# Steps of a seven-product matrix multiplication interleaved at their borders, with the first product passed between PSUM banks by VectorE

**Trace summary.** How to read it: one execution, slowest core, us unless ns; L and a number is a source line. 1 busy time by engine, 2 the same in 40 slices (tenths; PEclk the granted TensorE clock), 3 DMA queues, 4 the chain that set the end, 5 groups by cost and what they waited for, 6 DMA issues and landing times.

```text
span 1135.1 us, 15989 instructions; the slowest of 8 cores (1129.8 to 1135.1 us)
## 1 busy us (share of the span) xinstructions
PE 1089.2 (96%) x5024; PEld 487.4 (43%) x5024; DVE 570.8 (50%) x1265; ACT 357.2 (31%) x634; POOL 292.3 (26%) x269
## 2 busy tenths in 40 slices
PE   3999999999999999999999989999999998999997
PEld 2444444444444444444444434334443433444443
DVE  5277600345555555555555685666556663233333
ACT  4434343212222222222222235445555444111111
POOL 4000001001111111111111347776777776000000
PEclk9999999999999999999999999999999999999999
DMA  9988798633333333333444732262222229442321
GB/s 205 204 190 208 161 185 146 113 57 84 84 88 89 84 89 88 86 85 86 96 90 93 134 47 38 38 94 38 38 38 38 38 38 141 138 143 80 112 93 56
DMA packets 172514, 112.21 MB, mean 99 GB/s; under 512 B 146704, under 2 KB 148752, under 8 KB 172432
## 3 DMA queue, kind: packets, MB, share of 16 engines
q1 hardware_dynamic: 151680, 64.77, 25.2%
q0 software_dynamic: 19456, 41.96, 20.2%
q10 hardware_dynamic: 1296, 4.46, 1.2%
HBM read 83.89 MB, written 16.78 MB: 89 GB/s over the span
## 4 chain that ended last, share of the span: by engine, by line
PE 84%; issue 5%; POOL 4%; DVE 3%; ACT 2%; DMA 1%; POOLq 0%; ACTq 0%; DVEq 0%
PE ps L597 19%; PE ps L578 19%; PE ps L693 15%; PE ps L561 13%; PE ps L686 12%; POOL tmp L493 2%; PE ps L548 2%; DVE h_act L1146 2%; PE ps L628 1%; PE ps L636 1%; POOL tmp L498 1%; DMA xs<-x 1%; POOL wdT L422 1%; PE ps L682 1%; ACT tmp L814 1%
## 5 line engine op out<-in xcount | busy, mean ns | idle before, releaser
L578 PE MATMUL ps<-s_FM,eT 128*128 128x512 bf16 x1024 | 223.6, 379 | 0.0
L597 PE MATMUL ps<-s_tok,pT 128*128 128x512 bf16 x1024 | 223.5, 379 | 0.0
L693 PE MATMUL ps<-wdT,h_act 128*128 128x512 bf16 x768 | 165.9, 379 | 0.0
L578 PEld LDWEIGHTS ps<-s_FM,eT 128*128 128x128 bf16 x1024 | 100.3, 98 | 120.7
L597 PEld LDWEIGHTS ps<-s_tok,pT 128*128 128x128 bf16 x1024 | 100.1, 98 | 120.9
L784 ACT ACTIVATE S_sb<-S_sb,nmx 128x1024 bf16<-128x1024 f32 x64 | 72.7, 1136 | 215.9 <-DVE nmx L990 215.9
L981 DVE TENSOR_SCALAR_CACHE_REDUCE S_sb<-ps 128x1024 f32<-128x1024 f32 x64 | 78.3, 1223 | 71.5 <-PE ps L578 67.8
L693 PEld LDWEIGHTS ps<-wdT,h_act 128*128 128x128 bf16 x768 | 75.1, 98 | 90.6
L561 PE MATMUL ps<-xnT,wspT_sb 128*128 128x512 bf16 x448 | 97.3, 379 | 0.0
L686 PE MATMUL ps<-xn2T,wraw 128*128 128x512 bf16 x352 | 81.7, 378 | 9.9 <-ACT tmp L814 9.8
L686 PE MATMUL ps<-u_x,wraw 128*128 128x512 bf16 x352 | 83.1, 379 | 7.4 <-DVE tmp L1157 7.1
(11 more groups left out here) (107 smaller groups left out, 1097.9 us busy)
## 6 DMA issues: line engine op xcount, KB each, us to landing
xs<-x SPq DMA_DIRECT2D x24, 512.0 KB, 5.6
xr<-x POOLq DMA_DIRECT2D x16, 512.0 KB, 5.5
x_sc<-xr POOLq DMA_DIRECT2D x16, 512.0 KB, 3.0
x1b<-x_sc SPq DMA_DIRECT2D x16, 512.0 KB, 4.3
out<-ob SPq DMA_DIRECT2D x15, 512.0 KB, 4.1
wraw<-wg POOLq DMA_DIRECT2D x24, 256.0 KB, 6.9
wraw<-wu POOLq DMA_DIRECT2D x24, 256.0 KB, 7.8
wdT<-wdT POOLq DMA_DIRECT2D x24, 256.0 KB, 10.0
```

The lines of the kernel that those rows point to most:

```text
L578: mm = pe.matmul(bank(2 * slot + half), e_t[:, j, cols], s_FM[:, j, m0:m0 + 512], start=(j == 0), stop=(j == KC - 1))
L597: mm = pe.matmul(bank(pv_bank(t) + nb), pT[:, m, :], s_tok[:, m, nb * 512:(nb + 1) * 512], start=(m == 0), stop=(m == NT - 1))
L693: return pe.matmul(bank(2 * (t % 4) + nb), h_act[:, c, t * P:(t + 1) * P], wdT[c][:, nb * 512:(nb + 1) * 512], start=(c == 0), stop=(c == ...
```

**Starting point.**

| profiled execution before | |
|---|---|
| device time | 1136.68 us |
| span of the slowest core | 1135.1 us (all cores 1129.8 to 1135.1) |
| granted TensorE clock, mean of a core | 0.995 to 0.999 |
| PE busy | 1089.2 us (96%), 5024 matmuls |
| DVE busy | 570.8 us (50%) |
| ACT busy | 357.2 us (31%) |
| POOL busy | 292.3 us (26%) |
| PE waits for ACT copies at L814, in the steps | 9.8 us in 12 waits |
| PE waits for DVE subtractions at L1157, in the steps | 7.1 us in 19 waits |

**Computes.**

```python
# x: (4, 4096, 1024) f32; W_spin, W_global, W_J: 1024 x 1024 f32
# w_gate, w_up: (3072, 1024) int32; w_down: (1024, 3072) int32, values -127..127
def attn(x):
    s = einsum('bni,oi->bno', x, W_spin) + b_spin
    g = einsum('bmd,od->bmo', mean(s, axis=1, keepdims=True), W_global)
    e = einsum('bnd,od->bno', s, W_J)
    a = softmax(einsum('bnd,bmd->bnm', e, s) / sqrt(1024))
    return tanh(beta * (s + g + einsum('bnm,bmd->bnd', a, s)))

def ffn(x):                      # weights are scaled by 1/127
    h = silu(x @ w_gate.T / 127) * (x @ w_up.T / 127)
    return h @ w_down.T / 127

x = x + layernorm(attn(layernorm(x)))
x = x + layernorm(ffn(layernorm(x)))
```

**Change tried.** TensorE's list of products becomes one list over all steps. A step now begins with product 4 instead of 1, and its products 4 and 1 stand between products 7 and 6 of the step before. Product 4 is copied out of its bank by ScalarE; product 1 is then added in the bank, and VectorE writes the difference (the bank less the copy), which is product 1, into the second bank. ScalarE's copies from bank to bank and two of its four kinds of copies to SBUF go, and one of GpSimd's two operations for gate and for up. Three sums of x for the first half of the tokens are computed earlier, during the attention, and the others in another order. The weights of the down projection are loaded by pairs of chunks, and the first four token tiles go through chunks 0 to 11 and then through 12 to 23, where before tiles 0 and 1 went through all 24 chunks together and tiles 2 and 3 followed.

```diff
+PRODUCTS = [(0, 4, 0), (0, 4, 1), (0, 1, 0), (0, 1, 1)]
+for it_ in range(N_STEP):
+    PRODUCTS += [(it_, m_, gu_) for m_ in (3, 5, 2) for gu_ in range(2)]
+    for m_, next_m_ in ((7, 4), (6, 1)):
+        for gu_ in range(2):
+            if it_ + 1 < N_STEP:
+                PRODUCTS.append((it_ + 1, next_m_, gu_))
+            PRODUCTS.append((it_, m_, gu_))
...
             # GpSimd, in a step
                 for gu in range(2):
-                    gp.wait_ge(a_cp, 8 * it + 5 + 2 * gu)
-                    gp.tensor_tensor(out=t_14[gu][:], in0=t_14[gu][:],
-                                     in1=t_m1[gu][:], op=ALU.subtract
-                                     ).then_inc(l_e, 1)
-                    gp.wait_ge(a_cp, 8 * it + 6 + 2 * gu)
-                    gp.wait_ge(l_e, 4 * it + 2 * gu + 1)
+                    gp.wait_ge(a_cp, 4 * it + 3 + gu)
                     gp.tensor_tensor(out=t_13[gu][:], in0=t_13[gu][:],
-                                     in1=t_14[gu][:], op=ALU.add
+                                     in1=t_4[gu][:], op=ALU.add
                                      ).then_inc(l_e, 1)
...
             # TensorE, waits of a product
+                if m == 4:
...
+                elif m == 1:
+                    pe.wait_ge(a_cp, 4 * it + 1 + gu)
+                    pe.wait_ge(l_ws, 3 * p_ - 2)
+                elif m == 3:
+                    pe.wait_ge(v_w, 2 * it + 1 + gu)
+                elif m == 5:
+                    pe.wait_ge(v_ws, 2 * p_)
+                elif m == 2:
+                    pe.wait_ge(a_cp, 4 * it + 3 + gu)
+                elif m == 7:
+                    pe.wait_ge(v_c, 4 * it + 1 + gu)
+                    pe.wait_ge(l_ws, 3 * p_ - 1)
+                else:
+                    pe.wait_ge(v_c, 4 * it + 3 + gu)
+                    pe.wait_ge(l_ws, 3 * p_)
...
             # TensorE, down projection
+            for t in range(4):
...
+                down(t, range(HC // 2))
+            for t in range(4):
+                down(t, range(HC // 2, HC))
+            for t in range(4, NQ):
+                pe.wait_ge(v_o, t - 3)
+                down(t, range(HC))
...
             # ScalarE
+            def m4_copy(it, gu):
+                s.wait_ge(p_m, product_done(it, 4, gu))
+                if it >= 1:
+                    s.wait_ge(v_hs, 4 * (it - 1) + 1)
+                s.copy(out=t_4[gu][:], in_=bank(step_bank(it, gu, 0))
+                       ).then_inc(a_cp, 1)
...
+                for w in range(2):
+                    if it + 1 < N_STEP:
+                        m4_copy(it + 1, w)
+                    bank_silu(it, w)
...
             # VectorE
+                if t == NQ - 1:
+
+                    v.wait_ge(p_qk, 4 * NQ)
+                    for i in range(3):
+                        x_sum(0, i)
...
+            weight_sums(1)
             h_mul(2)
-            x_sum(0, 0)
             h_mul(3)
-            x_sum(0, 1)
+            x_sum(0, 3)
+            x_sum(0, 4)
             h_mul(4)
...
+            def first_product(it, gu):
+
+                v.wait_ge(p_m, product_done(it, 1, gu))
+                v.wait_ge(a_cp, 4 * it + 1 + gu)
...
+                v.tensor_tensor(out=bank(step_bank(it, gu, 1)),
+                                in0=bank(step_bank(it, gu, 0)),
+                                in1=t_4[gu][:], op=ALU.subtract
+                                ).then_inc(v_w, 1)
...
+                hidden(it, 0, 0, silu_b[0][:], bank(step_bank(it, 1, 0)))
+                if it + 1 < N_STEP:
+                    first_product(it + 1, 0)
+                    first_product(it + 1, 1)
```

More of the change, by code:

```diff
@@ L51 @@
 N_STEP = len(STEPS)
-PRODUCTS = [(1, 0), (1, 1), (4, 0), (3, 0), (4, 1), (3, 1), (5, 0), (2, 0),
-            (5, 1), (2, 1), (7, 0), (6, 0), (7, 1), (6, 1)]
-NP = len(PRODUCTS)
+PRODUCTS = [(0, 4, 0), (0, 4, 1), (0, 1, 0), (0, 1, 1)]
[6 more added lines that the diff above has]
+            PRODUCTS.append((it_, m_, gu_))
+POSITION = {prod: n for n, prod in enumerate(PRODUCTS)}
 def product_done(it, m, gu):
-    return NP * it + PRODUCTS.index((m, gu)) + 1
+    return POSITION[(it, m, gu)] + 1
 def build_program():
@@ L105, in build_program @@
         d_gu = [sems("d_gu0_", 2), sems("d_gu1_", 2)]
-        d_wd = sems("d_wd", HC)
+        d_wd = sems("d_wd", HC // 2)
         d_x1ld = sems("d_x1ld", 4)
@@ L123, in build_program @@
         v_ws = sem("v_ws")
+        v_w = sem("v_w")
         v_c = sem("v_c")
@@ L194, in build_program @@
                for i in range(6)]
-        t_m1, t_14, t_13 = tmp[0:2], tmp[2:4], tmp[4:6]
-        silu_b = tmp[0:2]
+        silu_b, t_4, t_13 = tmp[0:2], tmp[2:4], tmp[4:6]
         h_act = at("h_act", [P, HC, T], BF16, 96 * KB)
@@ L200, in build_program @@
               for i, o in enumerate((47, 51, 70, 74))]
[L202 to L208, removed]
+        wd_home = ([192 + 4 * i for i in range(3)]
+                   + [56 + 4 * i for i in range(3)]
+                   + [4 * i for i in range(4)] + [32, 36])
+        wdT = [at(f"wdT{c}", [P, 2, D], BF16, wd_home[c] * KB)
+               for c in range(HC // 2)]
         so = [204 * KB]
@@ L357, in x1_load @@
                 if t < 4:
-                    sp.wait_ge(p_m, NP * N_STEP)
+                    sp.wait_ge(p_m, len(PRODUCTS))
                     sp.wait_ge(d_x1st[t % 2], 16 * (NQ // 2))
@@ L421, in load_wd @@
             def load_wd(c):
-                gp.dma_start(out=wdT[c][:], in_=wd_r[:, c, :]
+                gp.dma_start(out=wdT[c][:], in_=wd_r[:, 2 * c:2 * c + 2, :]
                              ).then_inc(d_wd[c], 16)
@@ L474, in pool_prog @@
                     else:
-                        gp.wait_ge(p_m, NP * it)
+                        gp.wait_ge(p_m, product_done(it - 1, 6, 1))
                     load_pair(nxt)
                 if (p_, q) == (3, 1):
-                    gp.wait_ge(d_x1st[0], 16 * (NQ // 2))
-                    gp.wait_ge(d_x1st[1], 16 * (NQ // 2))
+                    for i in range(2):
+                        gp.wait_ge(d_x1st[i], 16 * (NQ // 2))
                     gp.wait_ge(d_xn2T, 16 * NQ)
-                    for c in range(WD_EARLY):
+                    for c in range(3):
                         load_wd(c)
                 if (p_, q) == (NPAIR - 1, 0):
-                    gp.wait_ge(p_m, NP * it)
-                    for c in range(WD_EARLY, WD_MID):
+                    gp.wait_ge(p_m, product_done(it - 1, 6, 1))
+                    for c in range(3, 6):
                         load_wd(c)
                 if (p_, q) == (NPAIR - 1, 1):
-                    gp.wait_ge(p_m, NP * it)
-                    for c in range(WD_MID, HC):
+                    gp.wait_ge(p_m, product_done(it - 1, 6, 1))
+                    for c in range(6, 8):
                         load_wd(c)
                 for gu in range(2):
-                    gp.wait_ge(a_cp, 8 * it + 5 + 2 * gu)
-                    gp.tensor_tensor(out=t_14[gu][:], in0=t_14[gu][:],
-                                     in1=t_m1[gu][:], op=ALU.subtract
-                                     ).then_inc(l_e, 1)
-                    gp.wait_ge(a_cp, 8 * it + 6 + 2 * gu)
-                    gp.wait_ge(l_e, 4 * it + 2 * gu + 1)
+                    gp.wait_ge(a_cp, 4 * it + 3 + gu)
                     gp.tensor_tensor(out=t_13[gu][:], in0=t_13[gu][:],
-                                     in1=t_14[gu][:], op=ALU.add
+                                     in1=t_4[gu][:], op=ALU.add
                                      ).then_inc(l_e, 1)
@@ L505, in pool_prog @@
                     weight_sum(nxt, 2)
+            for c in range(8, HC // 2):
+                load_wd(c)
         def pe_prog(pe):
@@ L640, in pe_prog @@
                 mm.then_inc(p_up, 1)
-            for it, (p_, q) in enumerate(STEPS):
+            for it, m, gu in PRODUCTS:
+                p_, q = STEPS[it]
                 s_ = p_ % 2
[L644 to L672, removed]
-                    else:
[L674 to L696, removed]
+                if m == 4:
+                    if it >= 2 and gu == 0:
+                        pe.wait_ge(a_sl, 4 * (it - 2) + 3)
+                    elif it >= 2:
+                        pe.wait_ge(v_hs, 4 * (it - 2) + 3)
+                    elif it == 1:
+                        pe.wait_ge(v_h, N_UNIT)
+                    else:
+                        pe.wait_ge(a_silu, (5, 7)[gu])
+                    for h in range(2):
+                        pe.wait_ge(d_gu[s_][h], 32 * (p_ // 2 + 1))
+                    if p_ == 1:
+                        pe.wait_ge(v_u, 5 * q + 5)
+                elif m == 1:
[13 more added lines that the diff above has]
+                    pe.wait_ge(l_ws, 3 * p_)
@@ new lines, in pe_prog @@
+                w, xo = w_operand(s_, gu, m), x_operand(q, m)
+                dst = bank(step_bank(it, gu, 0 if m in (1, 4, 5, 7) else 1))
+                for j in range(4):
+                    if m == 4:
```

(149 more changed lines are left out.)

**Estimate beforehand.** TensorE was taken to set the end: up to 27 + 3.65 = 30 us of its waits could go, 5 us would stay for a late chain, so 25 us come off. Predicted 1110 us, range 1105 to 1118.

**Outcome.** Change in run time: +0.61%.

The kernel became a little slower: 1144.29 us median of five runs (1140.83 us the lowest), the ratio to before is 1.0061 with a 95% interval of 1.004 to 1.0082. The forecast was 1110 us, 26 us less than before. In one of the five runs (1284.02 us), and further down in one of the four with GpSimd's differences left out (1250.66 us), cores ran at a granted clock of 0.88 to 0.90, so ratios and ranges go by the other runs and the profile shown is that of a further run of the changed kernel (1142.66 us).

What follows compares the result with a forecast made beforehand.

Steps and rivals of the forecast that it cites:

- What bounds the steps: TensorE in the seven-product steps: 266 us of matmuls in 293.1 us; up to 27 + 3.65 = 30 us of waits can go.
- the chain that stays: Next step's product 1 waits behind GpSimd's second addition: about 0.5 us late in half the steps, 11 x 0.5 = 5.5 us.
- The other half of the steps: Steps where GpSimd's weight sums do not slow VectorE's multiply; the forecast counted no lateness of the chain there.
- The strongest way to slower: If GpSimd slowed VectorE's six subtractions and two PSUM multiplies: 15.3 us a step, kernel near 1176 us; chance of slower 0.03.

**Why the prediction was wrong.**

**Main cause.** TensorE waited 28.7 us, at 21 borders of steps, for ScalarE's copy of the next step's product 4, and these waits took back what the new order had saved. The copy was late because it writes the tile from which VectorE still has to multiply the result of the step before. With two buffers of its own for the copy, and nothing on VectorE or GpSimd made faster, the waits fell to 0.4 us and the kernel took 1111.6 us, against 1144.3 with the shared buffer and 1136.1 before.

**What bounds the steps: right.** The forecast was that about 27 us of waits inside the steps and 3.65 us ahead of them could go, since 22 steps of 56 matmuls at 0.216 us need 266 us of the 293. With the buffer parted, the steps took 271.2 us, and the first of them started without that wait: 25.5 of the 30.6 us went. The old waits for copies and subtractions were gone from the changed kernel too. That 1111.6 us is close to the 1110 forecast is in part luck: the forecast had 5.5 us in it for the chain below, which costs TensorE 0.4 us there, and nothing for most of the 5 us of waits that were left.

**The step that failed: the size of the chain that stays.** The prediction had found this very chain: GpSimd's second addition, three subtractions, a multiply, the copy, then product 1. It priced its lateness at 0.5 us in every second step, 5.5 us in all. Measured: up to 2.28 us in those steps, and about 0.44 in the others, 28.7 us in all. In a slow step the chain, from the end of that addition to product 1, took 5.64 us (799.96 to 805.60) where the forecast summed 4.4, and it had 3.37 us before TensorE was free for product 1 (at 805.60 - 2.27 = 803.33) where the forecast, by its own sum, had 3.9. Four things were mis-sized:

- *The multiply.* It was put at up to 1.7 us, half of a row of the profile before that holds two multiplies in 3.33 us. The two were unlike: one took 2.60 us and the other the rest, about 0.7 us. (GpSimd's work beside the slow one is its weight differences, where the prediction says weight sums.) The slow one already held TensorE up before the change: the copy at 805.64, for which TensorE waited 0.88 us, waited for the multiply at 804.88, which stood behind the slow one on VectorE (rows below). In the new order the first multiply is the slow one, 2.50 us, and the copy waits for it directly. With GpSimd's weight differences left out, the mean of these multiplies fell from 1140 to 712 ns and the kernel took 1123.3 us.
- *The hand-overs between the engines.* The sum had none. Between the end of the addition and the start of product 1 they took 0.17, 0.18, 0.07 and 0.25 us, 0.67 us together. The subtractions (1.88 us, put at 2.1) and the copy (0.59, put at 0.6) were sized well enough.
- *GpSimd's additions.* They were taken as 1.3 us each, as before. In the slow steps two took 3.53 us, with VectorE's sums of weights (3.42 us for two) beside them, and the second ended 0.5 us later against TensorE than the forecast's sum has it.
- *The other half of the steps* was taken as free. There GpSimd issues four loads of weights (0.56 us each) before its additions, which begin 2.86 us after the step's first matmul (809.05 to 811.91) and 1.90 us in the slow steps (794.53 to 796.43). So the second addition ends no earlier (814.45, which is 5.40 us after the first matmul, against 5.43), and with a multiply of 0.70 us the chain still takes 3.84 us (to 818.29): TensorE waited 0.44 us.

The rows of the kernel before on the multiplies, timelines of GpSimd, VectorE and ScalarE:

```profile
801.84 2.57 POOL L439 TENSOR_TENSOR wraw<-wraw 128x1024 bf16<-128x1024 bf16 x1
802.35 2.60 DVE L1146 SCALAR_TENSOR_TENSOR h_act<-tmp,tmp 128x512 bf16<-128x512 f32 x1
804.88 0.67 DVE L1146 SCALAR_TENSOR_TENSOR h_act<-tmp,ps 128x512 bf16<-128x512 f32 x1
...
805.64 0.59 ACT L814 COPY tmp<-ps 128x512 f32<-128x512 f32 x1 [1.32 <-DVE h_act L1146]
```

**What was not in the sum: the clock after a wait.** In the traced core TensorE ran at about the lower of its two clock levels (granted clock 0.51 from 941.67 to 944.97) after two of the ten waits of 2.27 or 2.28 us, each time costing about 1.6 us. With the copy's own buffers the granted clock was 1.00 in every stretch of the steps. The kernel before had paid this once, and its profile showed it: behind the wait of 3.65 us eight matmuls took 3.37 us (669.18 to 672.55) at a granted clock of 0.50, so 1.6 of the 27 us called waits were clock. The next row of TensorE's timeline before gives the second of these starts:

```profile
672.55 3.64 PE L686 MATMUL ps<-xn2T,wraw 128*128 128x512 bf16 x16
```

Each wait also costs some 0.15 us beyond what is counted as wait: the step from 794.53 to 809.05 took 14.52 us, that is 12.10 us of matmuls, 2.27 us of wait and 0.15 more.

The sum for the changed kernel, from the first matmul of the steps to the down projection: 266 us of flow, 28.7 us for the copy, 1.0 us for the first product of the first step, 3.2 us of low clock, and about 3 us beside the waits make 302; measured are 302.65. So of time beside the flow about 30.6 us went and 36.5 came.

**The strongest way to slower did not happen.** It was that GpSimd would slow VectorE's six subtractions and two PSUM multiplies of a step as it slows the multiplies in SBUF. (The 13.3 us it was set against is the time of a whole step before, 293.1/22, and not VectorE's work in it.) The four subtractions of a step that read one tile in SBUF and one in PSUM took 672 to 689 ns in all 79 cases from 690 to 960 us, beside GpSimd or not, the two that form product 1 took 681 to 700 ns in all 44, and the multiplies with one input in PSUM 686 to 690 ns.

**What to carry to other kernels.**

When work of the next step is pulled forward, list for each tile that it writes who still has to read it: a buffer shared between "copy of the new" and "result of the old" ties two steps together that the new order was to overlap. Price the chain to that reader with the durations that its operations will have beside their new neighbours, and never with half of a merged row of two. Count the hand-overs too: here they came to 0.67 us, so a chain that by the durations alone ends within half a microsecond of its deadline has to be taken as late. Give it a buffer or a slot, and only then ask which engine is slow.

**What the runs showed of the hardware.**

A VectorE operation with both inputs in SBUF was held up while GpSimd worked: the multiply at 802.19 us took 2.50 us, about 0.69 us when alone. GpSimd's two differences ran from 799.92 to 804.12 us, and the multiply ended at 804.69, so it seems to have begun in earnest only when GpSimd was done. In the kernel before, the slow multiply ended 0.54 us after GpSimd's difference beside it (804.95 and 804.41). The Trainium skill, page "SBUF — State Buffer", section "Who interferes with whom", says that a VectorE instruction with two SBUF inputs contends with a GpSimd instruction that reads SBUF, and that one with at most one SBUF input, outside the modes that use two ports, does not. Both halves agree with this case: 2.50 us against 0.69 us, and 672 to 689 ns for the 79 subtractions with an input in PSUM.

The reverse was seen as well: GpSimd's additions took 1.77 us each beside VectorE's sums of weights, and 1.27 us each (2.54 us for two, at 811.91) in the steps without those sums.
